# A smaller, growing lead of the row pass, and the first maxima transferred on ScalarE's queue

### What is the reference?

```python
x = x + attention(layernorm(x), ...)
#   y = layernorm(x) * ln_w + ln_b;  q, k, v = y @ wq, wk, wv   (per head)
#   scores = q @ k.T / sqrt(8), causal;  weights = softmax(scores)
#   out = (weights @ v) @ wo + x
x = x + mixture_of_experts(layernorm(x), ...)   # 8 experts, capacity 512, a shared fallback
```

### What was edited?

Four things. The lead of the row pass is 24 pieces for group 1, 28 for group 2, 32 for group 3 and 36 from group 4 on (36 for all before). So 72 pieces stand before the first loop instead of 84, and the loops of groups 0, 1 and 2 have 52 pieces each instead of 48, spread over the whole loop. The first turn stands after 8 pieces of group 1 instead of 12. ScalarE issues the transfer of group 0's maxima right behind its own copy of them; SyncE issues all others as before. And the first eight column matmuls follow each of the last eight pieces, where one followed every second of the last 16.

```diff
-LEAD = 3
+LEADS = (24, 28, 32, 36)
+FIRST_TURN = 8
...
-    lead = LEAD * NU // HG
+
+    def lead(j):
+        return LEADS[min(j, len(LEADS)) - 1]
...
-    ring = rows(0, 0, NU) + rows(1, 0, BEFORE_TURN) + [("turn", 0)] + rows(1, BEFORE_TURN, lead)
+    ring = rows(0, 0, NU) + rows(1, 0, FIRST_TURN) + [("turn", 0)] + rows(1, FIRST_TURN, lead(1))
...
-    whole, total = sum(cost), sum(unit_width(u) for u in units)
+    whole = sum(cost)
     for i in range(groups):
-        work = rows(i + 1, lead, NU) + rows(i + 2, 0, BEFORE_TURN)
-        work += [("turn", i + 1)] * (i + 1 < groups) + rows(i + 2, BEFORE_TURN, lead)
+        work = rows(i + 1, lead(i + 1), NU) + rows(i + 2, 0, BEFORE_TURN)
+        work += [("turn", i + 1)] * (i + 1 < groups) + rows(i + 2, BEFORE_TURN, lead(i + 2))
+        total = sum(unit_width(units[x[2]]) for x in work if x[0] != "turn")
...
+        def load_maxima(eng, j):
+
+            eng.wait_ge(s_mrow, j + 1)
+            for p in range(PARTS):
+                eng.dma_start(QS[STACK + p:STACK + p + 1, j % G].rearrange("p h (t q) -> p (h t) q", q=P),
+                              mrow[p * HG * T:(p + 1) * HG * T, j % 2]).then_inc(s_ml[j % G], 16)
+
...
-                load_maxima(0)
...
-                        load_maxima(i + 1)
+                        load_maxima(sp, i + 1)
...
-                    c, odd = divmod(n - (len(slots[None]) - 2 * early), 2)
-                    if c >= 0 and odd:
+                    c = n - (len(slots[None]) - early)
+                    if c >= 0:
                         col(0, *divmod(c, HG))
...
                 maxima(0, ring.index(("turn", 0)) % ROWS)
+                load_maxima(act, 0)
```

More of the change, by code:

```diff
@@ L619, in _ @@
             def _(sp):
[L620 to L625, removed]
                 for j in range(1, 3):
```

### Where does the old version spend its time?

The page is one execution under the profiler, slowest core; times in us unless marked ns, Lnnn a source line. Parts: engine busy times, 40 slices in busy tenths (PEclk is TensorE's granted clock), DMA queues, the critical chain, the costliest instruction groups (busy, mean ns, idle before and its releaser), DMA issues. The chain is left out here.

```text
span 755.5 us, 13302 instructions
## 1 busy us (share of the span) xinstructions
PE 661.9 (88%) x4212; PEld 308.7 (41%) x4212; DVE 520.1 (69%) x1733; ACT 451.3 (60%) x1009; POOL 221.3 (29%) x337
## 2 busy tenths in 40 slices
PE   2674869999999999999999999999886799949893
PEld 1441223333333333333333333333226767646663
DVE  5846967989889889899899899888005775111322
ACT  3771025777777777777777777777784544505340
POOL 5654002223223223223223223223221004742554
PEclk9976557999999999999999999999999789979998
DMA  7455311021021021021021121000636003452620
GB/s 122 155 208 198 95 52 60 20 77 49 31 78 49 31 77 46 32 78 45 34 78 43 36 78 43 36 3 3 156 74 156 17 1 100 144 186 60 173 84 21
DMA packets 67219, 57.23 MB, mean 76 GB/s; under 512 B 33681, under 2 KB 61074, under 8 KB 64848
## 3 DMA queue, kind: packets, MB, share of 16 engines
q1 hardware_dynamic: 58352, 48.15, 21.4%
q0 software_dynamic: 2560, 6.03, 2.2%
q10 hardware_dynamic: 6240, 2.24, 1.4%
HBM read 34.65 MB, written 21.64 MB: 75 GB/s over the span
## 5 line engine op out<-in xcount | busy, mean ns | idle before, releaser
L798 ACT ACTIVATE probs<-psum 128x512 f32<-128x512 f32 (+3 forms) x768 | 328.0, 501 | 125.9 <-PE psum L750 124.4
L836 DVE CUSTOM_DVE_ANT_0 psum<-psum,causal 128x128 f32<-128x128 f32 (+3 forms) x512 | 243.7, 506 | 23.3 <-PE psum L707 22.6
L750 PE MATMUL psum<-QS,KS 75*128 75x512 bf16 (+3 forms) x768 | 234.5, 333 | 17.3 <-ACT probs L798 8.9
L707 PE MATMUL psum<-KS,QS 72*128 72x512 bf16 (+3 forms) x768 | 232.3, 349 | 13.8 <-PEq L319 9.7
L840 DVE TENSOR_REDUCE cand<-psum 128x1 f32<-128x512 f32 x256 | 176.1, 688 | 27.5 <-PE psum L707 26.5
L670 POOL TENSOR_SCALAR_AFFINE_SELECT probs<-probs 128x512 f32<-128x512 f32 x128 | 81.2, 634 | 296.9 <-ACT probs L798 296.9
L766 PE MATMUL psum<-probs,VS 128*32 128x512 f32 (+3 forms) x1536 | 165.7, 504 | 0.6 <-POOL probs L670 0.6
L750 PEld LDWEIGHTS psum<-QS,KS 75*128 75x128 bf16 x768 | 72.8, 98 | 210.2 <-ACT probs L798 157.4
L707 PEld LDWEIGHTS psum<-KS,QS 72*128 72x128 bf16 x768 | 76.4, 100 | 72.0 <-DVE cand L836 15.9
L836 DVE DVE_READ_ACCUMULATOR2_ANT cand<- 128x1 f32 x512 | 72.3, 141 | 0.0
L1176 POOL DMA_INDIRECT sorted_rows<-rowbuf,slot x32 | 31.5, 984 | 67.2 <-DVE slot L1399 57.7
(11 more groups left out here) (160 smaller groups left out, 506.4 us busy)
## 6 DMA issues: line engine op xcount, KB each, us to landing
QS<-q_parts SPq DMA_DIRECT2D x48, 192.0 KB
KS<-k_parts SPq DMA_DIRECT2D x48, 192.0 KB
sorted_rows<-empty SPq DMA_DIRECT2D x1, 4112.0 KB, 18.8
w_s<-in_L_ffn_w_dram SPq DMA_DIRECT2D x16, 256.0 KB, 3.6
VS<-v_columns SPq DMA_DIRECT2D x16, 236.0 KB, 15.0
q_parts<-parts SPq DMA_DIRECT2D x8, 384.0 KB, 4.0
k_parts<-parts SPq DMA_DIRECT2D x8, 384.0 KB, 3.2
v_columns<-vwin SPq DMA_DIRECT2D x8, 334.0 KB, 5.4
```

The source lines that it names most:

```text
L707: pe.matmul(psum[:, buf, 0:n], QS[0:STACK, g, h, qt * P:(qt + 1) * P], KS[0:STACK, g, h, c * 512:c * 512 + n], start=True, stop=True).then ...
L750: pe.matmul(cols[c % COLS][:, 0:n], KS[0:STACK + PARTS, g, h, kt * P:(kt + 1) * P], QS[0:STACK + PARTS, g, h, q0:q0 + n], start=True, stop ...
L798: act.activation(probs[:, R % 4, h, 0:n], cols[(R * HG + h) % COLS][:, 0:n], ACT.Exp).then_inc(s_exp, 1)
L836: dve.tensor_tensor_reduce(tile, tile, causal[:, 512 - n:], 1.0, MASKED, ALU.add, ALU.max, cand[:, j % 2, qt, h, 0:1]).then_inc(s_max, 1)
```

### How fast was the old version?

| | |
|---|---|
| median of three runs | 760.02 us |
| profiled execution: time, span | 757.21 us, 755.5 us |
| PE busy | 661.9 us (88%) |
| DVE busy | 520.1 us (69%) |
| ACT busy | 451.3 us (60%) |
| POOL busy | 221.3 us (29%) |

### What did the forecast say?

While the pipeline fills, VectorE's row pieces and half-clock TensorE bound, then both wait for the transfer; in the loop TensorE is nearly full. Sum: -6.5 + 2.4 + 0.8 = -3.3 us, giving 756.5 us, from 751 to 762.

### What happened to the run time?

Slower: a run takes 1.6% more time than it did.

The changed kernel took 771.16 us (median of four runs, 765.32 to 774.62) against 766.34 us for the kernel before (four runs, 755.2 to 773.24). The ratio, with the kernel before's two longest runs left out as disturbed, is 1.0156, with a 95% interval of 1.0103 to 1.0208.

A forecast was written before the change was run, and what follows sets the result against it.

The forecast's parts named there:

- coupling waits: First three groups' loop: four more pieces bring VectorE to 27.9 us busy, close to the limit; 0.8 us added.
- The start of the loop: Before the first value matmul: first column matmul near 102 us, then about 7 us; loop some 6.5 us earlier.
- most of the excess: Transfer of group 0's maxima: ten microseconds against a median of 2.7 us, mostly queueing behind group loads on SyncE's queue.
- The cost of twelve moved pieces: First three groups' loop: twelve pieces moved in cost TensorE 0.2 us each, 2.4 us in all.
- The clock's first rise: TensorE's granted clock rose at about 123.5 us, 15.4 us after dense work began; expected to move with that work.
- The way named for the slower side: First groups: clock still rises near 123.5, half of 6.5 us lost; VectorE limits, 5 us instead of 3.2: about 762 us.

### Why was the prediction wrong?

The forecast was 756.5 us, slightly faster; measured were 771.16 us and a ratio of 1.0156. The step that failed is the term for coupling waits (engines held up by one another in the loop), which allowed 0.8 us for a fuller VectorE; the trace shows 3.1 us of stops behind GpSimd and, by estimate, 8.5 us lost to the half clock behind them. The main cause of the slowdown is that the smaller lead moved the turn of the maxima in the loops of groups 0 and 1 from round 5 to round 7. There GpSimd, which runs its program in order, does the split of the maxima only behind the causal mask of round 8. TensorE stood 0.98 and 2.08 us at the two turns, and behind the second its clock was at half for 17.0 us. Shown by one edit: with the split ahead of the mask and nothing else changed the kernel took 755.01 us instead of 771.16, and the 17 us at half clock were gone from its trace. With only the lead of the changed kernel put back to 36 it took 753.91 us, faster than before by 0.8%. With the lead change and the columns' new place, but neither the new queue nor the earlier first turn, it took 773.0 us.

- **The start of the loop: right in its sum, by luck.** The forecast had the first column matmul near 102 us, about 7 us from there to the first value matmul, and so the loop 6.5 us earlier. Measured were 104.02 us, 5.5 us (7.7 before) and 6.3 us: the transfer brought 2 us less than forecast, and the columns' new place some 1.5 us more. The transfer still needed 6.9 us from issue to matmul on ScalarE's queue, against 9.9 us with the lead change alone on SyncE's, so about 3 us of the ten were the queue, not most of the excess; the rest stayed on a queue of its own. The Trainium skill (DMA: Bandwidth & Descriptors, "Issuing engines are not separate DMA queues") says that DMAs share the same engines whoever issues them, and that issuing from several engines saves only the time to initiate them. The trace agrees as far as it goes: the three issues took 1.88 us on ScalarE's queue and 6.04 us on SyncE's, 4.2 us less, so the 3.0 us saved are within the time to initiate, and the transfer still took 6.9 us beside the loads. Why the issues took longer on SyncE's queue, on which group loads had been issued before, isn't shown.
- **The cost of twelve moved pieces: about right.** It was put at 0.2 us each. In group 2's loop, which has 52 pieces but neither a stop nor a half clock, the part from ScalarE's copy of its first half to that of its second took 20.95 us (193.75 to 214.70) against 20.06 us before (182.88 to 202.94): 0.89 us for four pieces, 0.22 us each, an estimate of 2.7 us for twelve. In group 1 the price can't be read beside the fall; in the trace with the split ahead of the mask its loop was 1.8 us longer than before, twice group 2's 0.9.
- **The coupling waits: the step that failed.** Only VectorE's load was looked at, and 0.8 us was allowed for it. The trace shows 0.3 us of TensorE's waits put down to VectorE in the first groups. What was missed is that "after the rest of the row pass and 12 pieces" is a place in the loop that moves with the lead, and that another engine's program hangs on that place. The two stops were 3.1 us, and the fall behind the second cost, by estimate, half of 17.0 us, 8.5 us: 11.6 us where 0.8 were forecast. Between the traces of the changed kernel and of the one with the split ahead of the mask, the difference at group 3 is 9.4 us.
- **The clock's first rise: wrong in this trace, and whether by chance stays open.** It was to move earlier with the dense work, but lay at 126.9 us, 17.4 us into the loop instead of 7.7. The added 9.7 us at half clock cost, by estimate, about 4.9 us. Four programs identical up to there (the kernel before and three that differ from it only by a later turn in some loops from group 1 on) rose at 119.4, 119.4, 123.5 and 133.8 us, so one program's trace alone says little. But the three traces with 72 pieces ahead of the loop show 126.9, 127.8 and 131.0, 17 to 19 us into their loops, and of the five with 84 pieces four show 3 to 8 us and one 19; the one of them with ScalarE's queue rose at 118.7. One trace of each program can't tell whether the shorter filling makes a late rise likelier.
- **The sum, by the traces at group 3's copy:** -6.3 (start) + 2.7 (pieces) + 4.9 (rise) + 3.1 (stops) + 8.5 (fall) = +12.9 us; measured +11.8, so the estimates are 1.1 us too high together. The 4.2 us in the last group behind it go with a fall of the clock there. Whether that belongs to the lead is open: the last group took 20.7 us between its copies in the changed kernel and with the split ahead of the mask, 19.2 with the lead alone, and 16.5 before and with lead 36 throughout.
- **The way named for the slower side,** 762 us if the clock didn't rise earlier and VectorE became the limit, had the late rise in it, but laid the rest on VectorE.

What remains open is why equal stops differ: behind 2.08 us the clock fell for 17.0 us, behind 2.1 us in the kernel with the lead alone for 6.8. In the kernel before, with its turn moved to the head of round 7 in groups 1 and 5, it fell behind the one stop of 1.82 us for 3.4 us and behind the other not at all.

### What carries over to other kernels?

When a change shifts where work stands in a software pipeline, list for every engine what stands just ahead of it in program order at the new place; an engine that is 29% busy, as GpSimd was, still runs its list in order, and an item ready at 161.7 us can start at 167.4. Count a wait of TensorE not by its own length alone but also by the half clock that may follow it. And a change made of several parts can hide a gain: here the queue, the earlier turn and the columns' new place are together worth 0.8%, and the growing lead took that away and another 1.6%. Even with the split ahead of the mask the growing lead gained nothing: 755.01 us against 753.91 without it.

### What was not expected of the hardware?

Stops of TensorE of 0.8 to 1.0 us at a turn, five of them in four traces, had no fall of the clock behind them; stops of 1.8 to 2.1 us, four of them in three traces, had one behind three. The fall began 0.3 us (stop of 1.82) to 2 us behind the stop and lasted 3.4, 6.8 and 17.0 us, though TensorE's rows are busy throughout. The first rise to full clock came at 119.4 to 133.8 us in four programs that are the same up to there, though their first column matmuls lie within 0.9 us of each other (107.60 to 108.47). The Trainium skill (TensorE: Matmul & The Clock Gate, "Part 1: The HAM clock gate") says that the point of the rise varies from run to run, and puts it at 500 ns either way. The traces agree that it varies, but not on the size: there are 14.4 us between the earliest and the latest.
